# The attention-value product taken in f32 instead of split bf16

### What does this kernel compute?

```python
# x = x + attention(layernorm(x))
h = jnp.einsum('bse,end->bsnd', x, proj_weight)
q = jnp.einsum('bsnd,ndh->bsnh', h, attn_weight)
scores = jnp.einsum('bsnh,brnh->bsnr', q, h) / head_dim
w = jax.nn.softmax(scores, axis=-1)
v = jnp.einsum('brnd,ndh->brnh', h, value_weight)
attn_out = jnp.einsum('bsnr,brnh->bsnh', w, v)
attn_out = attn_out.reshape(b, s, -1)
return attn_out @ out_w.T + out_b
# x = x + ffn(layernorm(x))
gate = jax.nn.silu(_bitlinear(x, w_gate))
up = _bitlinear(x, w_up)
return _bitlinear(gate * up, w_down)
```

### Which lines change?

The value projection is kept as f32 (`vA`, `vB`) and the exponentials in `w32` go to TensorE as they are, in one f32 matmul for each head and chunk. VectorE's split of the exponentials and the low part of the values are gone, and the waits follow: the value product waits for the exponential, and the exponential waits for the value product that last read its slot of `w32`.

```diff
-        vA_hi = asb("vA_hi", [128, NRC * 65], BF16)
-        vA_lo = asb("vA_lo", [128, NRC * 65], BF16)
-        vB_hi = asb("vB_hi", [128, NRC * 65], BF16)
-        vB_lo = asb("vB_lo", [128, NRC * 65], BF16)
+        vA = asb("vA", [128, NRC * 65], F32)
+        vB = asb("vB", [128, NRC * 65], F32)
...
-                    for (hp, vh, vl) in ((0, vA_hi, vA_lo), (64, vB_hi, vB_lo)):
+                    for (hp, vb) in ((0, vA), (64, vB)):
                         pav = pb_av[(0 if hp == 0 else 2) + rc % 2]
-                        v.tensor_copy(vh[:, o:o + 64], pav[:, 0:64])
-                        v.memset(vh[:, o + 64:o + 65], 1.0)
-                        v.drain()
-                        v.tensor_tensor(vl[:, o:o + 64], pav[:, 0:64],
-                                        vh[:, o:o + 64], ALU.subtract)
-                        v.memset(vl[:, o + 64:o + 65], 0.0)
+                        v.tensor_copy(vb[:, o:o + 64], pav[:, 0:64])
+                        v.memset(vb[:, o + 64:o + 65], 1.0)
                     v_ve.inc(v.drain())
...
-                            v_w.w(te, bvw + 2 * rc + hidx + 1)
+                            a_e.w(te, bae + 2 * rc + hidx + 1)
...
-                            vh, vl = [(vA_hi, vA_lo), (vB_hi, vB_lo)][hidx]
+                            vb = [vA, vB][hidx]
                             o = rc * 65
-                            for k, (vv, ww) in enumerate(
-                                    ((vh, w_hi), (vh, w_lo), (vl, w_hi))):
-                                last = te.matmul(
-                                    pb_av[2 + hidx][0:65, 0:512],
-                                    vv[:, o:o + 65],
-                                    ww[:, wofs:wofs + 512],
-                                    start=(rc == 0 and k == 0),
-                                    stop=(rc == NRC - 1 and k == 2))
+                            last = te.matmul(
+                                pb_av[2 + hidx][0:65, 0:512],
+                                vb[:, o:o + 65],
+                                w32[:, wofs:wofs + 512],
+                                start=(rc == 0), stop=(rc == NRC - 1))
                         t_av.inc(last)
...
                             if rc >= 2:
-                                v_w.w(sc, bvw + 2 * rc - 2)
-                            elif bvw > 0:
-                                v_w.w(sc, bvw + 2 * rc - 2)
+                                t_av.w(sc, btav + rc - 1)
+                            elif btav > 0:
+                                t_av.w(sc, btav + rc - 1)
...
-                @blk.vector
-                def _(v):
-                    for rc in range(NRC):
-                        for hidx in range(2):
-                            a_e.w(v, bae + 2 * rc + hidx + 1)
-                            slot = (2 * (rc % 2) + hidx) * 512
-                            v.tensor_copy(w_hi[:, slot:slot + 512],
-                                          w32[:, slot:slot + 512])
-                            v.drain()
-                            v.tensor_tensor(w_lo[:, slot:slot + 512],
-                                            w32[:, slot:slot + 512],
-                                            w_hi[:, slot:slot + 512], ALU.subtract)
-                            v_w.inc(v.drain())
```

More of the change, by code:

```diff
@@ L563, in emit_attention @@
             (aw_f, vw_f, ow_f, aw_hi, aw_lo, vw_hi, vw_lo, ow_hi, ow_lo,
-             q_hi, q_lo, w32, w_hi, w_lo, mq_t, cbias, csc, crow,
+             q_hi, q_lo, w32, mq_t, cbias, csc, crow,
              attn_tm, attn_hi, attn_lo, rr_t, rhib, fbA_t, fbB_t, attnB_s) = T
@@ L959, in build_program @@
                      bsb("w32", [128, 4 * 512], F32),
-                     bsb("w_hi", [128, 4 * 512], BF16),
-                     bsb("w_lo", [128, 4 * 512], BF16),
                      bsb("mq_t", [128, 1], F32), bsb("cbias", [128, 4], F32),
```

### What did one profiled run look like?

The page is one execution under the profiler, slowest core; times in us unless marked ns, Lnnn a source line. Parts: engine busy times, 40 slices in busy tenths (PEclk is TensorE's granted clock), DMA queues, the critical chain, the costliest instruction groups (busy, mean ns, idle before and its releaser), DMA issues.

```text
span 8807.2 us, 90702 instructions; the slowest of 8 cores (8777.0 to 8807.2 us)
## 1 busy us (share of the span) xinstructions
PE 4700.5 (53%) x23590; PEld 1969.4 (22%) x23590; DVE 5353.0 (61%) x12112; ACT 1593.6 (18%) x2602; POOL 116.3 (1%) x134
## 2 busy tenths in 40 slices
PE   0015556676666764545666766677533633543543
PEld 0002222222222221222222222212222422322332
DVE  5664467777777776457777777767355355345344
ACT  0000013233232331002323323223100000000000
POOL 1010000000000000000000000000000000000000
PEclk9996678888888887667888888878565665666666
DMA  8640000000000001000000000000221321322222
GB/s 264 232 141 29 29 9 2 5 2 2 4 2 2 1 2 37 29 25 4 2 4 2 2 4 2 1 2 1 70 75 61 113 73 63 110 72 73 95 77 77
DMA packets 126676, 396.57 MB, mean 45 GB/s; under 512 B 17507, under 2 KB 17635, under 8 KB 113892
## 3 DMA queue, kind: packets, MB, share of 16 engines
q1 hardware_dynamic: 114340, 353.00, 12.2%
q0 software_dynamic: 11840, 37.78, 1.4%
HBM read 352.95 MB, written 33.55 MB: 44 GB/s over the span
## 4 chain that ended last, share of the span: by engine, by line
DVE 49%; PE 23%; issue 12%; DVEq 8%; DMA 6%; ACT 1%; SPq 0%; ACTq 0%; POOLq 0%; POOL 0%
DVE w_lo L858 15%; DVE w_hi L855 9%; PE pb_av L469 4%; PE pb_av L669 3%; PE pf_u L1317 2%; PE pf_g L1311 2%; PE pf_d L1317 2%; PE pf_d L1311 2%; PE pf_d L1498 2%; DVE ln_lo L487 2%; DVE ln_hi L485 2%; PE pb_av L775 2%; PE pb_s L795 1%; DVE f_guq L1472 1%; DMA f_wd<-wdq 1%
## 5 line engine op out<-in xcount | busy, mean ns | idle before, releaser
L836 ACT ACTIVATE w<-pb_s,cbias 128x512 f32<-128x512 f32 x2048 | 1297.1, 684 | 1804.8 <-PE pb_s L795 1709.2
L858 DVE TENSOR_TENSOR w_lo<-w,w_hi 128x512 bf16<-128x512 f32 x2048 | 1416.7, 692 | 155.0 <-issue 0.9
L855 DVE CAST w_hi<-w 128x512 bf16<-128x512 f32 x2048 | 874.6, 427 | 429.7 <-issue 364.0
L775 PE MATMUL pb_av<-w_hi,vB_hi 128*65 128x512 bf16 x1024 | 391.6, 382 | 427.1 <-DVEq L861 426.7
L795 PE MATMUL pb_s<-q_hi,h_hi 64*128 64x512 bf16 x2048 | 447.2, 404 | 262.7 <-DVEq L720 153.5
L1498 PE MATMUL pf_d<-f_guq,f_wd 128*128 128x256 bf16 x2048 | 255.4, 289 | 593.1 <-DVE f_guq L1472 542.9
L1287 ACT ACTIVATE f_si<-f_gr 128x256 f32<-128x256 f32 x256 | 106.6, 416 | 2015.4 <-DVEq L1343 1183.9
L775 PE MATMUL pb_av<-w_hi,vA_hi 128*65 128x512 bf16 x1024 | 417.5, 408 | 79.2 <-DVEq L861 79.2
L795 PE MATMUL pb_s<-q_lo,h_hi 64*128 64x512 bf16 x2048 | 439.1, 396 | 0.0
L795 PE MATMUL pb_s<-q_hi,h_lo 64*128 64x512 bf16 x2048 | 436.9, 394 | 0.0
L775 PE MATMUL pb_av<-w_hi,vA_lo 128*65 128x512 bf16 x1024 | 395.2, 386 | 0.0
(11 more groups left out here) (230 smaller groups left out, 7086.8 us busy)
## 6 DMA issues: line engine op xcount, KB each, us to landing
f_wg<-wgq SPq DMA_DIRECT2D x256, 256.0 KB, 2.7
f_wu<-wuq SPq DMA_DIRECT2D x256, 256.0 KB, 3.0
f_wd<-wdq SPq DMA_DIRECT2D x64, 1024.0 KB, 5.5
wraw<-wgT SPq DMA_DIRECT2D x16, 2048.0 KB, 9.5
wraw<-wuT SPq DMA_DIRECT2D x16, 2048.0 KB, 9.3
wraw<-wdT SPq DMA_DIRECT2D x64, 512.0 KB, 3.9
xa<-x_full SPq DMA_DIRECT2D x64, 512.0 KB, 3.3
x_tm<-x_full SPq DMA_DIRECT2D x16, 512.0 KB, 13.5
```

The lines of the kernel that those rows point to most:

```text
L775: last = te.matmul(pb_av[2 + hidx][0:65, 0:512], vv[:, o:o + 65], ww[:, wofs:wofs + 512], start=(rc == 0 and k == 0), stop=(rc == NRC - 1 ...
L836: a_e.inc(sc.activation(w32[:, slot:slot + 512], pb_s[hidx][:, 0:512], AFT.Exp, bias=cbias[:, 2 * scpar + hidx:2 * scpar + hidx + 1], scal ...
L855: v.tensor_copy(w_hi[:, slot:slot + 512], w32[:, slot:slot + 512])
L858: v.tensor_tensor(w_lo[:, slot:slot + 512], w32[:, slot:slot + 512], w_hi[:, slot:slot + 512], ALU.subtract)
```

### How fast was the old version?

| what | us |
|---|---|
| median of the timed runs (8811.82 to 8862.04) | 8836.93 |
| the profiled execution, its own time | 8808.77 |
| its span, slowest core | 8807.2 |
| TensorE matmul busy | 4700.5 (53%) |
| VectorE busy | 5353.0 (61%) |
| ScalarE busy | 1593.6 (18%) |
| mean granted TensorE clock of the slowest core | 0.769 of full speed |

### Faster or slower?

The edit saved 4.8% of the run time.

The changed kernel is faster: the ratio to the kernel before is 0.9515, 95% interval 0.9477 to 0.9553. Times the median of the kernel before (8826.16 us in the same comparison) that is 8398 us. The plain median of all its executions is 8486.85 us, because in several of them one die was granted a lower TensorE clock; the ratio leaves those out. The profiled execution has a span of 8383.0 us against 8807.2 before.

The account below looks back on a forecast made before the run. The prediction took VectorE's split of the exponentials to set the 2.75 us attention round. From 8837 us it took 246 (rounds) and 157 (value projection), giving 8434, then went slightly lower for block openings to 8400 us; range 8150 to 8780 us.

Parts of the forecast that it names:

- The direction and the bound before: Attention round of 2.75 us: VectorE's cast and subtraction set it, TensorE idling 0.42 us; faster by over 2% at chance 0.75.
- The bound after: Attention round: TensorE sets it next, scores up to 0.75 us then two f32 matmuls; exponentials of 1.27 us fit under that.
- The price of the f32 matmul: Attention round: 0.88 us each, middle of 0.52 to 1.24; round 2.51 us, 246 us saved over 1024 rounds.
- The value projection: Value projection, where VectorE evicts: the subtraction goes for both heads, 157 us saved.
- The opening of the blocks: Block openings: TensorE no longer waits for splits queued behind residual adds; slightly lower, from 8434 to 8400 us.
- The total: Whole kernel: 8837 - 246 - 157 = 8434 us, taken slightly lower to 8400 us.
- The other side: Attention round: f32 matmul at 1.24 us, round 3.23 us, 490 us lost, kernel 9170 us; slower by over 2% at chance 0.14.
- Break-even: Attention round: (2.75 - 0.75) / 2 = 1.0 us for each f32 matmul.

### Why was the prediction right?

The main cause is that VectorE's cast and subtraction of the exponentials left the path. They made the attention round, over 128 keys, 2.77 us long; without them TensorE sets it at 2.62 us, and with the openings and ends of the blocks of 512 queries this gave 250 of the 424 us. With the split put back as unread work beside the f32 matmul the round was 2.76 us again, and the kernel took 0.976 of the time before instead of 0.9515, which is 219 us of the gain lost again. The second cause is the subtraction that VectorE no longer makes when it evicts the value projection: 163 us.

- **The direction and the bound before.** The prediction took VectorE's split as the limit of the round. In the kernel before, the chain of work that ended last is 69.1% subtraction and 28.5% cast there, and putting that work back brought the round back. Right.
- **The bound after.** It said that TensorE would set the round next, with the exponentials under its cover. In the changed kernel TensorE has no idle time in a round: 0.76 us of scores and 1.86 us of value product. Right.
- **The price of the f32 matmul, the mis-sized term.** The prediction bounded it by f32 transposes, 0.52 to 1.24 us, and took the middle, 0.88 us, without a reason for the middle; from this came a round of 2.51 us and 246 us saved. It is 0.93 us and the round 2.623 us: (2.767 - 2.623) x 1024 = 148 us. The transposes were work of another kind: each is one record, while an f32 matmul runs as two, 0.43 us apart, so 0.86 us for both. The Trainium skill ("FP8 and Floating Point Precision", TensorE Precision Notes) lists true f32 as four passes through the array; the trace agrees, 0.86 us against 4 x 0.215. The other 0.07 us, 0.14 in a round, is lost where TensorE goes from the scores to the value product and back: 1.86 = 4 x 0.43 + 0.14. It is not lost where the weights change, since at the end of a block, where no scores stand between, f32 matmuls with new weights start every 0.86 us. Bf16 matmuls lose nearly as much at the same two places: six took 1.41 us, not 6 x 0.215 = 1.29. A price by rate alone leaves this out.
- **The value projection.** Predicted 157 us from the busy and idle time of the dropped subtraction. It went from 308.7 to 146.0 us, 163 us; with only the low part of the values left out the kernel took 0.983 of the time before, 151 us less. Right, since VectorE's eviction was what TensorE waited for in that stage (209.6 us before, 56.8 us after).
- **The opening of the blocks.** The prediction named it, TensorE waiting for splits queued behind the residual adds, but only went "slightly lower" for it, from 8434 to 8400 us. It was worth more: the first five rounds of the 32 blocks took 91.9 us less, of which 23 are the rounds' own, so 69 us. With the adds queued behind the first splits, and nothing else changed, the kernel took 0.994 of the time before, 53 us less, and the opening was shortened by about half as much as in the changed kernel, so about half of this is queue order. The rest is argued and not shown.
- **The end of the blocks, not in the sum.** The last exponentials of a block also had to be split before the last value product. Without the split a block ended 1.2 us sooner, 38 us over 32 blocks, of which some 34 are beyond the round's own gain. No run takes this by itself.
- **The total.** 8400 us were predicted; 0.9515 x 8826 is 8398. That they agree so closely is luck: the rounds gave 98 us less than the sum said, while the openings gave 35 more than the 34 allowed for them, the ends of the blocks 34 and the projection 6.
- **The other side.** The slower case needed an f32 matmul of 1.24 us. Break-even was 1.0 us and 0.93 was measured: the gain in the rounds hung on 0.07 us. That f32 is the dear part shows in a further run: with the exponentials written as bf16 and three bf16 matmuls kept, but no split (and so without the low part of the exponentials), the round was 2.27 us and the kernel took 0.930 of the time before, even with the old value projection.

### What carries over to other kernels?

When an engine that sets a loop is freed, work out the next engine's round: here VectorE lost 2412 us of busy time and the span 424. Price the operation that replaces the old one from rows of its own kind, add what is lost where the engine changes from one kind of work to the next, and compare the price with the break-even, which the timeline gives directly. Look also at the beginning and the end of the loop, where other work of the freed engine stands in the same queue or the last results are waited for: there the gain per occurrence can be many times that of a round (here about 3.3 us for an opening with residual adds and 1.0 us for an end, against 0.14 us).

### What did the runs show of the hardware that was not expected?

- One f32 matmul of the program appears as two matmul records and two weight loads, 0.43 us from start to start for 512 columns at a granted clock of 1.00, twice the 0.215 us of a bf16 matmul. One f32 product thus costs 0.93 us in this loop, against 1.41 / 2 = 0.71 us for three bf16 matmuls of the same size.
- Between the score matmuls, which use 64 rows of the array for each head, and the value product, which uses 128, TensorE lost, beyond the 0.76 us of the scores, 0.14 us a round with f32 and 0.12 us with bf16; between value products with different weights it lost nothing that the rows show.
- The score matmuls of the two heads share their time: six of them take 0.76 us when both heads are ready together, as in the rounds of the changed kernel, and in the kernel with bf16 exponentials and no split, where VectorE paces nothing, 0.94 us in one round and 0.76 in another.
- After TensorE had idled for 2.43 us at the opening of a block, its granted clock was 0.50 in the next 3.1 us (0.99 while it idled). In the kernel before, this low clock was seen in 15 of 21 such blocks, and their openings were 0.9 us longer than those of the other 6.
